# Attention head loop on eight cores: values four iterations behind the scores, deeper row and probability buffers, and the last absorbed weight groups inside the third and fourth iteration

### What is the reference?

```python
def _L0_attn_b_ref(x, mask, freqs_cos, freqs_sin, w_cq, q_norm_w, w_dq_nope, w_dq_rope, w_ckv, kv_norm_w, w_dk_nope, w_dv, w_k_rope, w_proj):
    nq = _rmsnorm(x @ w_cq, q_norm_w)                 # 192 wide
    q_nope = (nq @ w_dq_nope)                         # 16 heads x 128
    q_rope = (nq @ w_dq_rope)                         # 16 heads x 64
    nkv = _rmsnorm(x @ w_ckv, kv_norm_w)              # 64 wide
    k_nope = (nkv @ w_dk_nope)
    v = (nkv @ w_dv) * (1.0 / jnp.sqrt(jnp.float32(h * d_v)))
    k_rope = (x @ w_k_rope)
    q_rope, k_rope = _apply_rope(q_rope, k_rope, freqs_cos, freqs_sin)
    scores = jnp.einsum('bhqd,bhkd->bhqk', q, k) * attn_scale
    scores = jnp.where(causal[None, None], scores, -jnp.inf)
    probs = jax.nn.softmax(scores, axis=-1)
    out = jnp.einsum('bhqk,bhkd->bhqd', probs, v)
    return out.transpose(0, 2, 1, 3).reshape(b, s, h * d_v) @ w_proj

x = x + linear_attention(_layernorm(x))
x = x + ffn(_layernorm(x))
x = x + latent_attention(_layernorm(x))
x = x + ffn(_layernorm(x))
```

### Which lines change?

The values of a head are now done four iterations after its scores instead of three, with five buffers of turned probabilities instead of four (the fifth lies in tiles of x that are no longer used) and three buffers of rows instead of two. The last factor group (C, group 3) leaves the tile stage and is made in iteration 2 of the loop; the last matrix group (M, group 3) is made whole in iteration 3, behind the head's scores of the first own tile. The rounding of the values to float16 moves from VectorE to GpSimd (`split_values`). One early query has another bank, one `latents_lo` stands earlier, `w_proj` is loaded in three pieces into other places, and the last values are ordered anew behind the loop.

```diff
@@ -721,7 +721,7 @@
 
 
-LATENT_LOADS = 17
+LATENT_LOADS = 19
 
...
@@ -753,7 +753,10 @@
...
         sp.dma_start(to[:, :, 0:RQ], dq[:, heads, :]).then_inc(lat, 16)
         sp.dma_start(to[:, :, RQ:2 * P], dq[:, heads, P:RQ]).then_inc(lat, 16)
-    sp.dma_start(L.w_proj[:, :, :], ins["w_proj"].rearrange("(h p) n -> p h n", p=P)).then_inc(lat, 16)
+    proj = ins["w_proj"].rearrange("(h p) n -> p h n", p=P)
+    for heads in (slice(0, Absorption.PREP), slice(Absorption.PREP, late), slice(late, H)):
+        to = L.w_proj[:, Absorption.proj_place(heads.start):Absorption.proj_place(heads.stop - 1) + 1, :]
+        sp.dma_start(to, proj[:, heads, :]).then_inc(lat, 16)
 
...
@@ -796,10 +799,12 @@
...
     NG = H // PREP
     QUERIES_AT = {0: 1, 2: 2}
-    OUTPUTS_AT = {1: 1, 3: 2, 4: 3}
-    IN_LOOP = {2: range(0, 2), 3: range(2, PREP)}
+    OUTPUTS_AT = {1: 1, 3: 2}
+    OUTPUTS_IN_LOOP, QUERIES_IN_LOOP = 2, 3
 
     place = staticmethod(lambda h: (h + Absorption.PREP) % H)
+    proj_place = staticmethod(lambda h: h if h < Absorption.PREP else
+                              h + Absorption.PREP if h < H - Absorption.PREP else h - H // 2)
 
...
@@ -809,24 +814,23 @@
...
             "m_products", "m_kept", "c_products", "c_hi_done", "c_lo_done"))
 
-    def multiply_queries(self, pe, g, part=range(PREP)):
+    def multiply_queries(self, pe, g):
         L = self.L
...
             pe.wait_ge(L.w_lat_loaded, 16 * LATENT_LOADS)
         elif g == self.NG - 1:
-            pe.wait_ge(self.early_q_lo_done, 2)
+            pe.wait_ge(self.c_lo_done, self.NG)
         else:
...
         if g == 1:
             pe.wait_ge(self.ffn_added, HALF)
-        for n in part:
+        for n in range(self.PREP):
             h = g * self.PREP + n
...
                 mm = L.nc.tensor.matmul(self.m_banks[g][:, at], L.w_dq[:, self.place(h), kk * P:(kk + 1) * P], L.w_dk[:, h, :],
                                         start=True, stop=True)
-        if part.stop == self.PREP:
-            mm.then_inc(self.m_products, 1)
+        mm.then_inc(self.m_products, 1)
 
...
@@ -837,7 +841,7 @@
...
             h = g * self.PREP + n
             half = slice(n % 2 * RKV, (n % 2 + 1) * RKV)
-            mm = L.nc.tensor.matmul(self.c_banks[g][half, n // 2 * D:(n // 2 + 1) * D], L.w_dv[:, h, :], L.w_proj[:, h, :],
+            mm = L.nc.tensor.matmul(self.c_banks[g][half, n // 2 * D:(n // 2 + 1) * D], L.w_dv[:, h, :], L.w_proj[:, self.proj_place(h), :],
                                     start=True, stop=True)
...
@@ -1237,7 +1241,8 @@
...
         half_min = sb("half_min", [P, 2])
         neg_max = sb("neg_max", [P, 2, NOWN])
-        PT = 4
+        PT = 5
+        LAG = PT - 1
         r_sum = sb("r_sum", [P, 2, NOWN])
...
@@ -1245,12 +1250,16 @@
...
         in_xn = L.xn[:, NOWN:TPB, :].rearrange("p t d -> p (t d)").bitcast(F16).rearrange(
             "p (a k n) -> p a k n", a=2, n=P)
-        p_hi, p_lo = ([*(sb(f"{n}{i}", [P, BLOCKS, P], F16) for i in range(PT - 1)), in_xn[:, a, :, :]]
+        others = [slice((t + 1) * D, (t + OWN_STEP) * D) for t in OWN]
+        in_x = [L.x[:, at].bitcast(F16).rearrange("p (k n) -> p k n", n=P) for at in others]
+        p_hi, p_lo = ([*(sb(f"{n}{i}", [P, BLOCKS, P], F16) for i in range(PT - 2)), in_xn[:, a, :, :], in_x[a]]
                       for a, n in enumerate(("p_hi", "p_lo")))
         KO = H * RKV // P
         o = L.o[:, 0:NOWN * H * RKV].rearrange("p (t n) -> p t n", t=NOWN)
-        rows_hi, rows_lo = (L.o[:, n:n + ROWS].bitcast(F16).rearrange("p (h k) -> p h k", h=2)
-                            for n in (NOWN * H * RKV, NOWN * H * RKV + ROWS))
+        RT = 3
+        rows_hi, rows_lo = ([*(L.o[:, n + i * ROWS // 2:n + (i + 1) * ROWS // 2].bitcast(F16) for i in range(RT - 1)),
+                             sb(name, [P, ROWS], F16)]
+                            for n, name in ((NOWN * H * RKV, "rows_hi"), (NOWN * H * RKV + ROWS, "rows_lo")))
         ot_hi = sb("ot_hi", [P, NOWN, KO, P], F32R)
...
@@ -1258,8 +1267,8 @@
...
         xt_done, xt_copied, proj_done, q_squared, squared = (sem(n) for n in (
             "xt_done", "xt_copied", "proj_done", "q_squared", "squared"))
-        ms_kept, rrms_done, nq_scaled, lat_done, v_lo_done = (sem(n) for n in (
-            "ms_kept", "rrms_done", "nq_scaled", "lat_done", "v_lo_done"))
+        ms_kept, rrms_done, nq_scaled, lat_done, v_hi_done, v_lo_done = (sem(n) for n in (
+            "ms_kept", "rrms_done", "nq_scaled", "lat_done", "v_hi_done", "v_lo_done"))
         nq_again, lt_done, k_hi_done, k_lo_done, nq_hi_done, nq_lo_done = (sem(n) for n in (
...
@@ -1270,18 +1279,18 @@
...
         pt_done, p_hi_done, p_lo_done = sem("pt_done"), sem("p_hi_done"), sem("p_lo_done")
         rows_hi_done, rows_lo_done = ([sem(f"rows_{n}{i}_done") for i in range(NOWN)] for n in ("hi", "lo"))
-        hi_turned, lo_turned = ([sem(f"{n}{i}_turned") for i in range(2)] for n in ("hi", "lo"))
+        hi_turned, lo_turned = ([sem(f"{n}{i}_turned") for i in range(RT)] for n in ("hi", "lo"))
         pv_done, r_sum_done, o_kept, ones_set = (sem(n) for n in ("pv_done", "r_sum_done", "o_kept", "ones_set"))
...
         rest = range(HALF + 1, TPB)
         EARLY = 2
-        LATS = 3
+        LATS = 2
         turn_b = L.banks[0]
         proj_b = L.banks[2:4]
         turned_b = L.banks[4:6]
-        early_q_b = L.banks[6:8]
+        early_q_b = [L.banks[6], L.banks[1]]
         turned_of = lambda i: L.banks[6] if i == TPB - 2 else turned_b[i % 2]
...
@@ -1294,9 +1303,9 @@
...
         pt_b = [L.banks[0], L.banks[1], L.banks[6]]
         kept_pt_b = L.banks[5]
-        o_b, last_o_b = (bank[:, 0:NOWN * (RKV + 1)].rearrange("p (t n) -> p t n", t=NOWN)
-                         for bank in (L.banks[7], pt_b[2]))
-        values_of = lambda h: last_o_b if h == H - 1 else o_b
+        o_b, next_o_b, last_o_b = (bank[:, 0:NOWN * (RKV + 1)].rearrange("p (t n) -> p t n", t=NOWN)
+                                   for bank in (L.banks[7], *pt_b[1:]))
+        values_of = lambda h: last_o_b if h == H - 1 else next_o_b if h == H - 2 else o_b
 
...
@@ -1306,7 +1315,7 @@
...
 
         LAST = H - 1
-        turns = lambda h: 16 * (h // 2 + 1)
+        turns = lambda h: 16 * (h // RT + 1)
 
...
@@ -1332,7 +1341,7 @@
...
                         sp.wait_ge(rows_done[0], h + 1)
                     n = BLOCKS if h < BY_PE else TPB
-                    sp.dma_start_transpose(turned[h % PT][:, 0:n, :], rows[:, h % 2, 0:n * P]).then_inc(signal[h % 2], 16)
+                    sp.dma_start_transpose(turned[h % PT][:, 0:n, :], rows[h % RT][:, 0:n * P]).then_inc(signal[h % RT], 16)
             own_ffn.sync(sp)
...
@@ -1350,7 +1359,9 @@
...
 
             def split_values(i):
-                pool.wait_ge(lat_done, LATS * (i + 1))
+                pool.wait_ge(lat_done, LATS * i + 1)
+                nc.gpsimd.tensor_copy(v16[:, order[i], 0:RKV], lat[:, i % 2, 2 * P:2 * P + RKV]).then_inc(v_hi_done, 1)
+                pool.wait_ge(v_hi_done, i + 1)
                 nc.gpsimd.tensor_tensor(v16[:, order[i], LO], lat[:, i % 2, 2 * P:2 * P + RKV],
...
@@ -1377,10 +1388,10 @@
...
 
                 pool.wait_ge(rows_hi_done[0], h + 1)
-                if h >= 2:
-                    pool.wait_ge(lo_turned[h % 2], turns(h - 2))
-                nc.gpsimd.tensor_tensor(rows_lo[:, h % 2, columns(0)], probs[:, h % 2, columns(0)],
-                                        rows_hi[:, h % 2, columns(0)], ALU.subtract).then_inc(rows_lo_done[0], 1)
+                if h >= RT:
+                    pool.wait_ge(lo_turned[h % RT], turns(h - RT))
+                nc.gpsimd.tensor_tensor(rows_lo[h % RT][:, columns(0)], probs[:, h % 2, columns(0)],
+                                        rows_hi[h % RT][:, columns(0)], ALU.subtract).then_inc(rows_lo_done[0], 1)
 
...
@@ -1389,8 +1400,8 @@
...
                 else:
                     split_values(i - 1)
-                if i - 2 in range(EARLY):
-                    head_lo(i - 2)
+                if i - 3 in range(EARLY):
+                    head_lo(i - 3)
             head_in(EARLY)
...
@@ -1417,7 +1428,6 @@
...
                 scaled(dst[:, 2 * P:2 * P + RKV], RQ, RKV, 1, lat_done)
                 nc.vector.tensor_copy(dst[:, 2 * P + RKV:3 * P], src[:, RQ + RKV:PROJ]).then_inc(lat_done, 1)
-                scaled(v16[:, t, 0:RKV], RQ, RKV, 1, lat_done)
 
...
@@ -1466,12 +1476,12 @@
...
 
                 dve.wait_ge(rows_hi_done[1], h + 1)
-                if h >= 2:
-                    dve.wait_ge(lo_turned[h % 2], turns(h - 2))
+                if h >= RT:
+                    dve.wait_ge(lo_turned[h % RT], turns(h - RT))
                 elif h == 0:
                     dve.wait_ge(absorbed.m_products, absorbed.NG - 1)
-                nc.vector.tensor_tensor(rows_lo[:, h % 2, columns(1)], s_b[1][h % 2].rearrange("p a n -> p (a n)"),
-                                        rows_hi[:, h % 2, columns(1)], ALU.subtract).then_inc(rows_lo_done[1], 1)
```

(80 more changed lines are left out.)

### What did one profiled run look like?

One profiled execution on the slowest core, in us unless ns is written; L12 is line 12 of the kernel. 1 busy time (PEld: TensorE's weight loads), 2 busy tenths in 40 slices (PEclk: granted clock), 3 DMA queues, 4 the chain that ended last, 5 costly groups with the idle time before them and its releaser, 6 DMA issues.

```text
span 216.6 us, 4686 instructions; the slowest of 8 cores (214.6 to 216.6 us)
## 1 busy us (share of the span) xinstructions
PE 204.3 (94%) x1731; PEld 177.0 (82%) x1731; DVE 150.5 (69%) x397; ACT 128.8 (59%) x242; POOL 95.5 (44%) x151
## 2 busy tenths in 40 slices
PE   6899999888999999999999998999999999999894
PEld 6689988687888988889786687898798986898893
DVE  2575312896578365667779988998898999856453
ACT  2436765636434332326367589899799997734651
POOL 3347299653020000720365759889788872000000
DMA  4898975599000000000000009999999999900001
GB/s 122 250 260 225 169 181 120 148 264 345 29 0 0 0 3 0 0 0 5 0 0 0 3 0 219 122 260 158 235 194 243 186 175 267 98 3 2 0 3 48
DMA packets 69144, 23.47 MB, mean 108 GB/s; under 512 B 58752, under 2 KB 69120, under 8 KB 69120
## 3 DMA queue, kind: packets, MB, share of 16 engines
q1 hardware_dynamic: 69120, 23.16, 51.8%
HBM read 11.36 MB, written 0.26 MB: 54 GB/s over the span
## 4 chain that ended last, share of the span: by engine, by line
PE 72%; DVE 11%; DMA 8%; ACT 3%; issue 2%; SPq 1%; POOL 0%; DVEq 0%; ACTq 0%
PE pair L1041 14%; PE pair L1752 9%; PE pair L621 8%; PE one L1056 6%; PE one L1788 6%; DMA b_p_lo<-wide 5%; PE pair L1177 4%; DMA w_raw<-in_wu_t 3%; PE pair L1737 3%; PE pair L590 3%; PE pair L1703 2%; DVE wide L1473 2%; PE one L1186 2%; PE pair L1855 2%; PE one L630 2%
## 5 line engine op out<-in xcount | busy, mean ns | idle before, releaser
L1752 PE MATMUL pair<-b_kq 128*128 128x512 f32 x120 | 32.5, 406 | 1.6 <-DVE wide L1473 1.3
L1752 PEld LDWEIGHTS pair<-b_kq 128*128 128x128 f32 x120 | 21.1, 189 | 6.1 <-issue 1.8
L201 POOL TENSOR_TENSOR ln_var_eps<-ln_mv,eps 128x2 f32<-128x2 f32 (+3 forms) x11 | 2.2, 201 | 43.6 <-DVE ln_mv L194 43.4
L1382 POOL TENSOR_TENSOR wide<-wide 128x512 f16<-128x512 f32 x14 | 16.2, 1160 | 7.3 <-ACT wide L1632 5.8
L1473 DVE TENSOR_TENSOR wide<-pair,wide 128x1024 f16<-128x1024 f32 x15 | 18.3, 1221 | 0.8 <-DMA b_p_lo<-wide 0.7
L995 ACT ACTIVATE f_gate<-pair,gate_s 128x512 f32<-128x512 f32 (+1 forms) x12 | 8.3, 689 | 16.8 <-PE pair L1041 16.8
L1041 PE MATMUL pair<-f_xt_hi,gu_hi 128*128 128x512 f32 x44 | 17.6, 400 | 0.6 <-ACT f_xt_hi L988 0.6
L1614 ACT ACTIVATE pair<-pair,b_neg_max 128x1024 f32<-128x1024 f32 x15 | 16.3, 1086 | 2.8 <-DVE b_neg_max L1455 2.8
L1041 PE MATMUL pair<-f_xt_hi,gu_lo 128*128 128x512 f32 x44 | 17.4, 396 | 0.0
L1788 PE MATMUL one<-b_v,b_p_hi 128*128 128x65 f16 (+1 forms) x288 | 14.8, 193 | 1.4 <-DMA b_p_lo<-wide 1.4
L1632 ACT ACTIVATE wide<-pair 128x1024 f16<-128x1024 f32 x15 | 15.4, 1025 | 0.8 <-DMA b_p_hi<-wide 0.7
(11 more groups left out here) (237 smaller groups left out, 615.7 us busy)
## 6 DMA issues: line engine op xcount, KB each, us to landing
wide<-in_w_proj SPq DMA_DIRECT2D x1, 2048.0 KB, 10.6
wide<-in_w_dq_nope_t SPq DMA_DIRECT2D x1, 1152.0 KB, 6.0
x_res<-in_x SPq DMA_DIRECT2D x3, 256.0 KB, 7.5
wide<-in_w_dq_nope_t SPq DMA_DIRECT2D x2, 384.0 KB, 7.5
wide<-in_gate_t SPq DMA_DIRECT2D x2, 320.0 KB, 5.8
wide<-in_up_t SPq DMA_DIRECT2D x2, 320.0 KB, 3.9
wide<-in_down_t SPq DMA_DIRECT2D x1, 640.0 KB, 4.9
w_dk<-in_w_dk_nope_t SPq DMA_DIRECT2D x1, 512.0 KB, 7.0
```

What stands on the lines that cost most here:

```text
L1382: nc.gpsimd.tensor_tensor(rows_lo[:, h % 2, columns(0)], probs[:, h % 2, columns(0)], rows_hi[:, h % 2, columns(0)], ALU.subtract).then_in ...
L1752: mm = nc.tensor.matmul(s_b[i][h % 2][:, a, :], q[:, h % 2, own], keys[:, a * CH:(a + 1) * CH], start=(n == 0), stop=(n == len(terms) - 1))
```

### What were the times without the change?

| | |
|---|---|
| median of 3 runs | 220.71 us (219.57 to 220.8) |
| profiled execution, its own time | 218.32 us |
| span of its slowest core | 216.6 us (cores 214.6 to 216.6) |
| TensorE (PE) busy | 204.3 us, 94% |
| VectorE (DVE) busy | 150.5 us, 69% |
| ScalarE (ACT) busy | 128.8 us, 59% |
| GpSimd (POOL) busy | 95.5 us, 44% |
| loop of heads | from about 124 us to about 192 us |

### Faster or slower?

New time over old: 1.023, so slower.

The changed kernel took 226.1 us (median of 5 runs, 224.12 to 227.49) against 220.71 us before: a ratio of 1.023, with a 95% interval of 1.0155 to 1.0304. Two of the five runs (226.1 and 227.49 us) were in the chip's slower state; the other three have a median of 224.8 us, and the ratio uses them alone. The changed kernel is slower by over 1%, about 5 us by the ratio, where 2.3 us had been forecast and the range ended at 224.6 us; whether it is over 2% the interval leaves open.

The account below looks back on a forecast made before the run. TensorE was taken to bound mid-loop iterations (about 3.86 us), a VectorE and ScalarE chain the first ones. Terms: 3.1 - 0.8 + 0.2 - 0.1 = 2.4 us more; forecast 223.0 us, range 219.8 to 224.6 us.

Parts of the forecast that it names:

- The factor group would stop VectorE for about 3.1 us: Iteration 2 of the loop: VectorE's minima of head 2 begin near 133.9 us instead of 130.86 us, 3.1 us later.
- The wait in the middle of the loop gives back 0.8 us: Mid-loop, near 152.7 us: the wait for turned probabilities goes, saving about 0.8 us with what it delays.
- The tail costs only 0.2 us more: Behind the loop: the 0.94 us wait at 190.02 us goes, about 1.1 us of values move there; 0.2 us more.
- The start of the loop gains 0.1 us: Ahead of the loop: TensorE loses 1.0 us of products, VectorE eight roundings, GpSimd takes those roundings; 0.1 us gained.

### Why was the prediction right in the third iteration and wrong in size?

The forecast was 223.0 us, 2.3 us above the kernel before; measured were 226.1 us, with a ratio of 1.023 (1.0155 to 1.0304). The direction held, the size didn't. The step that failed most is the tail behind the loop, put at 0.2 us and measured at 2.1 us.

**The main cause.** Two losses of about 1% each add up. The weight groups in the third and fourth iteration, put alone into the kernel before, gave a ratio of 1.0104 (1.0045 to 1.0164). The changed kernel with the weight groups back in their old places, which leaves the lag of four with its buffers and the roundings on GpSimd, gave 1.0106 (1.0064 to 1.0148). Their sum is 1.021. In the trace of the changed kernel they are 2.94 us between the scores of heads 2 and 3, and 2.13 us behind the loop (medians of eight cores).

**The factor group would stop VectorE for about 3.1 us: right.** VectorE waited 3.40 us for the high part of the factors, and the scores of head 3 came 2.94 us later behind those of head 2 (6.79 instead of 3.85 us). The part can't start before ScalarE has finished what stands ahead of it in its program, rounding the last rows of head 1. With the high part two operations sooner in ScalarE's program, and the same work, the wait was 2.16 us and the distance 5.54 us. The Trainium skill states in its page "PSUM — Partial Sum Buffer", section "Engine vs sequencer instructions": "ScalarE/VectorE/GpSimdE queues are strict FIFO." By that rule the trace agrees: on core 0 head 2's scores began at 131.31 us, and VectorE, which in the kernel before took their first half up 0.97 us after they began, took it up only at 135.22 us, behind the part that it had waited 3.40 us for.

**What that step left out.** First, a second limit lies right behind the first one: with the factor group back in the tile stage, the distance fell only to 5.22 us, since the matrix group in one piece (1.89 us on TensorE) then stands ahead of head 3's scores. Second, TensorE's clock. In these iterations, with idle stretches of 0.3 to 1.8 us ahead of TensorE's matmuls, the granted clock fell to 1.2 GHz on five of eight cores, and on four of them six scores matmuls took 2.44 to 2.89 us instead of 1.62 us. That made head 3 to head 4 up to 0.9 us longer, and on the fifth core (nine matmuls in 3.23 us) head 4 to head 5 1.6 us longer. On the three cores that kept their clock these distances were 4.03 and 3.85 us, as before. The Trainium skill ("TensorE: Matmul & The Clock Gate", section "What's actually happening") names idleness of TensorE as what brings the lower level. The trace agrees with the direction; core 5 had the same waits and kept 2.4 GHz. The prediction had no term for the clock.

**The wait in the middle of the loop gives back 0.8 us: right on the slowest core, 0.2 us on the median one.** It was read from core 1, where head 4 to head 15 took 43.25 us, 0.85 us more than the 42.40 us that seven of eight cores took after the change. On four of the eight cores before, the excess was at most 0.1 us, and the median core lost 0.18 us. The time goes by the slowest core, though: with each core's excess taken from its span, the slowest span before would have been about 215.8 us instead of 216.6 us (an estimate from these spans and distances). This step isn't what made the forecast too low.

**The tail costs only 0.2 us more: wrong, and the largest miss.** I counted the wait for transposed probabilities behind the loop as filled by the values that moved there. That takes the landing of the last transpose as unchanged. TensorE did come to head 14's values later, 8.94 us behind head 15's first scores instead of about 8.1 us, and the old landing at 8.5 us would have left no wait. But the transpose landed at 10.4 us. So the wait stayed, and grew from 0.94 us on the slowest core of before to 1.0 to 2.6 us on seven cores of the changed one, and the tail grew from 10.84 to 12.97 us. In both kernels the end of this stretch is set by the last transpose: its issue, its landing, and then the values of heads 14 and 15. In the kernel before, its issue followed VectorE's low rows at once, 3.73 us behind head 15's first scores; in the changed one it stood behind a queue and came at 5.70 us. The end of SyncE's queue shows it, first in the kernel before, then in the changed one (core 6 of both; start us, us):

```profile
178.31 1.41 SPq L1335 DMA_TRANSPOSE b_p_hi<-wide  x1
179.81 1.41 SPq L1335 DMA_TRANSPOSE b_p_lo<-wide  x1
181.31 1.32 SPq L1335 DMA_TRANSPOSE b_p_hi<-wide  x1
183.28 1.23 SPq L1335 DMA_TRANSPOSE b_p_lo<-wide  x1
```

```profile
182.79 2.72 SPq L1344 DMA_TRANSPOSE b_p_lo<-wide  x1
185.61 2.89 SPq L1344 DMA_TRANSPOSE ln_xn<-wide  x2
188.59 1.32 SPq L1344 DMA_TRANSPOSE x_res<-b_rows_hi  x1
189.96 1.31 SPq L1344 DMA_TRANSPOSE x_res<-b_rows_lo  x1
```

Head 15's first scores started at 179.54 and 184.34 us. Before, head 13's two issues lie around that time and head 14's high part has a gap ahead of its low part. After, head 13's issues start 1.3 us behind it and everything follows without a gap. From head 3 to head 13 the issues ran at 3.74 to 3.93 us a head before, at or near the loop's 3.86 us, and at 4.0 to 4.3 us after. What the third row buffer does is shown by taking it away in the changed kernel: issue 3.85 us, landing 6.7 us, no wait for it on any core, tail 11.60 us. What is left over the old 10.84 us, about 0.8 us, comes with the lag of four: a whole head of values more behind the loop, as the prediction had reasoned. But the buffer isn't pure loss. With two of them ScalarE waited for transposes inside the loop, 2.3 us in total on one core, and the times with two and three row buffers aren't told apart (1.0062 and 1.0106, with overlapping intervals, where the weight groups stay in their old places).

**The start of the loop gains 0.1 us: it gained nothing, which is near.** A whole group of products left the tile stage (1.0 us of TensorE), and VectorE lost eight roundings, yet from the first transpose of that stage to head 2's scores it took 26.84 us, against 26.82 us before. GpSimd set that start. Its last low value ended at 125.74 us on core 0 (125.44 + 0.30) and the whole scores started at 125.83 us, with every rounding now a 0.24 us operation of its own. The profile puts TensorE's wait down to VectorE, but VectorE's part had ended at 124.92 us; the scores also wait for `v_lo_done`, which GpSimd's last low value gives:

```profile
124.63 0.29 DVE L1444 TENSOR_TENSOR b_kq<-pair,b_kq 128x128 fp32r<-128x128 f32 x1
...
125.12 0.24 POOL L1363 CAST b_v<-b_lat 128x64 f16<-128x64 f32 x1
125.44 0.30 POOL L1365 TENSOR_TENSOR b_v<-b_lat,b_v 128x64 f16<-128x64 f32 x1
...
125.83 0.93 PE L1771 MATMUL pair<-b_kq 128*128 128x512 f32 x3 [0.85 <-DVE b_kq L1444]
```

**Still open.** Why the transposes run slower with values four behind. From a transpose's first packet on the DMA engines to its last, heads 3 to 12, it took 1.92 us on average before, 1.88 us with the weight groups alone, 1.99 to 2.01 us in the four kernels with three row buffers, and 1.95 and 2.00 us in the two with two row buffers; at two a head, 2.00 us is above the loop's 3.86 us a head. The places of the new buffers and the greater number in flight were not tried apart.

The traces show one thing that goes with slow transposes: fetches of instructions by the same DMA engines. Of the 1280 transposes of heads 3 to 12 in all eight traces, 242 took over 2.5 us, and every one of them overlapped such a fetch; the 751 that overlapped none took 1.57 us on average and at most 2.2 us. The last transpose shows it too. In the kernel before it landed 4.3 to 5.1 us after its issue, with a fetch beside it on every core; in the two kernels with values four behind and two row buffers it landed 2.7 to 2.9 us after, and its packets overlapped no fetch. In the changed kernel a fetch lay beside one or both of the last two transposes on every core. From issue to landing, core 6 before (183.28 to 188.12 us), then core 5 of the changed kernel with two row buffers (186.59 to 189.37 us):

```profile
q1 hardware_dynamic: 1457, 0.36, 83.7%
q8 instruction: 1, 0.02, 2.2%
q14 instruction: 1, 0.01, 0.4%
b_p_lo<-wide SPq DMA_TRANSPOSE x1, 4.8
```

```profile
q1 hardware_dynamic: 1739, 0.43, 69.7%
x_res<-wide SPq DMA_TRANSPOSE x1, 2.8
```

So part of the landing's 3.7 us between three and two row buffers (10.4 and 6.7 us) is the issue, 1.85 us, and about as much goes with the fetch. That the fetch is the cause isn't shown: a longer transfer is also likelier to meet one, and no run moved the fetches.

### What carries over to other kernels?

Work that is moved into a loop's idle time needs the idle time of every engine it passes through, and at its place in each engine's program: here TensorE had the gap, but VectorE was made to wait for ScalarE. Work put in front of a wait for a DMA removes it only if the transfer stays where it was: follow the transfer to its issue, and ask what the same change does to that. And read a saving from all cores before counting it: a stall of 0.85 us on the slowest core was 0.18 us on the median one, and a time that goes by the slowest core can gain more than the median one does.

### What did the hardware show that I had not expected?

The clock could take part of any local gain back. In the changed kernel idle stretches of 0.3, 0.4 and 0.7 us on TensorE stood ahead of the scores of head 3 on every core, and the clock fell there on some cores and not on others: with the same waits six matmuls took 1.62 us on core 5 and 2.89 us on core 2. Behind the longer wait at the end the clock fell on two cores, for 1.5 us each, and one of them was the slowest. And a deeper buffer moved a wait without removing it: the third row buffer freed ScalarE inside the loop (42.40 us on nearly every core) and the last transpose was issued 1.85 us later at its end (5.70 us behind head 15's first scores instead of 3.85 us). And in the loops of all eight traces no transpose took over 2.2 us without an instruction fetch beside it.
